# Combine stage of a macaron block: shared-expert down products split into two pairs at two places

**Profiler page.** One profiled execution on the slowest core, in us unless ns is written; L12 is line 12 of the kernel. 1 busy time (PEld: TensorE's weight loads), 2 busy tenths in 40 slices (PEclk: granted clock), 3 DMA queues, 4 the chain that ended last, 5 costly groups with the idle time before them and its releaser, 6 DMA issues. The chain is left out here.

```text
span 1321.8 us, 37860 instructions
## 1 busy us (share of the span) xinstructions
PE 1144.1 (87%) x14036; PEld 850.7 (64%) x14036; DVE 953.6 (72%) x2205; ACT 775.6 (59%) x1882; POOL 526.9 (40%) x738
## 2 busy tenths in 40 slices
PE   1875999988849979999999999998968589998985
PEld 1664999967738834455555555543946489997874
DVE  6666666656778969888888888980875956664765
ACT  1644666662225625788888888887446356665521
POOL 0642444345634431332233233242435154443564
PEclk9976999989979977999999999999969689998989
DMA  7421444422255671222222222200244034443443
GB/s 209 129 82 41 134 131 133 120 77 75 81 175 180 214 171 35 65 67 64 60 68 68 63 64 68 76 4 5 94 146 146 1 113 132 132 132 93 118 125 117
DMA packets 100985, 132.36 MB, mean 100 GB/s; under 512 B 20252, under 2 KB 85724, under 8 KB 100828
## 3 DMA queue, kind: packets, MB, share of 16 engines
q1 hardware_dynamic: 79324, 86.07, 22.4%
q0 software_dynamic: 13056, 35.67, 10.1%
q10 hardware_dynamic: 8448, 8.39, 1.9%
HBM read 81.35 MB, written 48.23 MB: 98 GB/s over the span
## 5 line engine op out<-in xcount | busy, mean ns | idle before, releaser
L1775 ACT ACTIVATE s_PR<-s_ps_b 128x512 f32<-128x512 f32 (+3 forms) x768 | 328.3, 499 | 98.3 <-PE s_ps_b L1891 91.2
L1796 DVE TENSOR_REDUCE s_MX<-s_ps_a 128x1 f32<-128x512 f32 (+15 forms) x640 | 338.5, 591 | 38.1 <-PE s_ps_a L1867 34.8
L1891 PE MATMUL s_ps_b<-QO,KO 99*32 99x512 bf16 (+3 forms) x3072 | 226.2, 329 | 9.5 <-DMA QO<-s_NMS 7.3
L1746 POOL TENSOR_SCALAR_AFFINE_SELECT s_PR<-s_PR 128x256 f32<-128x256 f32 x256 | 103.7, 408 | 283.4 <-ACT s_PR L1775 282.7
L821 POOL DMA_INDIRECT f_XG<-xn_scratch,f_tok_u x144 | 136.4, 947 | 197.7 <-PE f_ps_x L917 139.1
L1867 PE MATMUL s_ps_a<-KO,QO 96*32 96x512 bf16 (+15 forms) x3072 | 202.2, 325 | 0.0
L1032 POOL DMA_INDIRECT f_YG<-y_scratch,f_slots_u x128 | 127.3, 995 | 109.5 <-DVE X L1143 42.0
L1908 PE MATMUL s_ps_o<-s_PR,s_VG 128*17 128x512 f32 (+3 forms) x1536 | 159.4, 489 | 0.5 <-POOL s_PR L1746 0.2
L927 PE MATMUL f_ps_u<-f_W,f_xh 128*128 x576 | 153.5, 349 | 0.0
L1891 PEld LDWEIGHTS s_ps_b<-QO,KO 99*32 99x32 bf16 x3072 | 79.8, 95 | 87.0 <-ACT s_PR L1775 57.6
L949 PE MATMUL f_ps_y<-f_W,f_hh 112*128 (+1 forms) x576 | 121.1, 303 | 1.6 <-DVE f_hh L881 1.4
(11 more groups left out here) (229 smaller groups left out, 2596.0 us busy)
## 6 DMA issues: line engine op xcount, KB each, us to landing
y_scratch<-f_YS SPq DMA_DIRECT2D x144, 128.0 KB
qk_scratch<-p_QK SPq DMA_DIRECT2D x32, 384.0 KB, 3.1
QO<-qk_scratch SPq DMA_DIRECT2D x96, 128.0 KB, 3.1
KO<-qk_scratch SPq DMA_DIRECT2D x96, 128.0 KB, 3.0
xn_scratch<-f_XN ACTq DMA_DIRECT2D x16, 512.0 KB, 3.8
f_RAW<-in_w_up SPq DMA_DIRECT2D x16, 352.0 KB, 3.3
X<-in_x SPq DMA_DIRECT2D x4, 1024.0 KB, 9.5
x_scratch<-X SPq DMA_DIRECT2D x1, 4096.0 KB
```

The source lines that it names most:

```text
L1746: nc.gpsimd.affine_select(out=tile, in_=tile, compare_op=ALU.is_ge, fill=0.0, base=0, pattern=[[0, 2], [1, P]], channel_multiplier=-1)\
L1775: nc.scalar.activation(PR[:, u // 2 % SLOTS, u % 2, 0:W - lo], ps_b[u % RING][:, lo:W], ACT.Exp, scale=SCALE).then_inc(exp_done, 1)
L1796: nc.vector.tensor_reduce(MX[:, src, s:s + halves, m], ps_a[slot][:, 0:halves * keys].rearrange("p (s n) -> p s n", s=halves), AX.X, ALU.m ...
L1891: last = nc.tensor.matmul(ps_b[u % RING][strip, lo:W], KO[k][0:RM, h, i * P + strip.start:i * P + strip.stop], QO[k][0:RM, h, hf * W + lo: ...
```

**Starting point.**

| | us |
|---|---|
| median of three runs | 1329.24 (1328.7 to 1335.25) |
| the profiled execution | 1323.48, its span 1321.8 |
| TensorE busy in 1240 to 1260 us | 20.00 of 20.00 |
| VectorE, ScalarE, GpSimd busy in the same | 14.26, 6.14, 13.77 |
| last up product of the second layer begins | 1305.34 |
| last down product begins, ends | 1313.56, 1313.84 |
| last add on VectorE ends | about 1319.1 |

**Computes.**

```python
def ffn(xn):                       # xn = layernorm(x), 4096 x 256
    scores = sigmoid(xn @ gate_w.T)            # 8 experts
    topk_w, topk_idx = top_k(scores, 2)
    topk_w = topk_w / (topk_w.sum(-1) + 1e-20) * 2.5
    shared_out = silu(xn @ shared_wg.T) * (xn @ shared_wu.T) @ shared_wd.T   # width 352
    h = silu(einsum('td,efd->etf', xn, exp_wg)) * einsum('td,efd->etf', xn, exp_wu)
    all_out = einsum('etf,edf->etd', h, exp_wd)
    picked = all_out[topk_idx, arange(T)[:, None]]
    return shared_out + (topk_w[..., None] * picked).sum(1)

x = x + 0.5 * ffn(layernorm(x))
x = x + attention(layernorm(x))
x = x + 0.5 * ffn(layernorm(x))
```

**Patch.** A window's downs are issued as two pairs of 18 matmuls. The first pair of window w-1 still stands behind the second chunk's up products of window w, the second pair now behind the third chunk's. VectorE's two shared adds move with them: the first from behind the second chunk's low part to behind the third's and one routed add, the second into the window after. For the last window the downs are written in another order: the first tile of both pairs takes its first two chunks before the last chunk's low part is waited for, and the rest follows. The number of matmuls stays the same.

```diff
--- before.py
+++ after.py
@@ -1116,18 +1116,17 @@
 
             routed_so_far, shared_so_far, counted = [0], [0], [0]
 
-            def add_shared(w):
-
-                for pair in range(2):
-                    n = 2 * w + pair
-                    t = T0 + 2 * n
-                    if t < routed_so_far[0]:
-                        dve.wait_ge(added, min(t + 2, routed_so_far[0]))
-                    dve.wait_ge(y_done, n + 1)
-                    x_t = X[:, t:t + 2, :]
-                    nc.vector.scalar_tensor_tensor(x_t, ps_y[pair][:, :].rearrange("p (i d) -> p i d", i=2), HALF, x_t,
-                                                   ALU.mult, ALU.add).then_inc(shared_added, 1)
-                shared_so_far[0] = T0 + 4 * (w + 1)
+            def add_shared(w, pair):
+
+                n = 2 * w + pair
+                t = T0 + 2 * n
+                if t < routed_so_far[0]:
+                    dve.wait_ge(added, min(t + 2, routed_so_far[0]))
+                dve.wait_ge(y_done, n + 1)
+                x_t = X[:, t:t + 2, :]
+                nc.vector.scalar_tensor_tensor(x_t, ps_y[pair][:, :].rearrange("p (i d) -> p i d", i=2), HALF, x_t,
+                                               ALU.mult, ALU.add).then_inc(shared_added, 1)
+                shared_so_far[0] = t + 2
 
             def add_routed():
                 t = routed_so_far[0]
@@ -1164,23 +1163,27 @@
                 if w >= 1:
                     add_routed()
                 h_low(w, 0)
+                if w >= 2:
+                    add_shared(w - 2, 1)
                 add_routed()
                 statistics(2)
                 gated_h(w, 1)
                 h_low(w, 1)
                 add_routed()
-                if w >= 1:
-                    add_shared(w - 1)
                 statistics(2)
                 gated_h(w, 2)
                 h_low(w, 2)
                 add_routed()
+                if w >= 1:
+                    add_shared(w - 1, 0)
                 add_routed()
                 statistics(2)
+            add_shared(NW - 2, 1)
             while routed_so_far[0] < NT - 2:
                 statistics(1)
                 add_routed()
-            add_shared(NW - 1)
+            for pair in range(2):
+                add_shared(NW - 1, pair)
             while routed_so_far[0] < NT:
                 statistics(2)
                 add_routed()
@@ -1212,19 +1215,36 @@
                                                 xs[x][:, w % 2, c, :], start=i == 0, stop=i == 5)
                     last.then_inc(up_done, 1)
 
-            def down(w):
+            def down(w, pair):
                 pe.wait_ge(hl_done, HC * (w + 1))
-                plan = split_passes(HC)
+                if w >= 1:
+                    pe.wait_ge(shared_added, 2 * w + pair - 1)
+                for i in range(2):
+                    down_chunks(w, pair, i, range(HC))
+                last_down[0].then_inc(y_done, 1)
+
+            last_down = [None]
+
+            def down_chunks(w, pair, i, chunks):
+                at = (2 * pair + i) * P
+                for m in chunks:
+                    used = CHUNKS[m][1]
+                    for n, (a, b) in enumerate(((0, 0), (0, 1), (1, 0))):
+                        last_down[0] = nc.tensor.matmul(
+                            ps_y[pair][:, i * D:(i + 1) * D], hs[a][0:used, w % 2, m, at:at + P], WS[b][0:used, m, :],
+                            start=m == 0 and n == 0, stop=m == HC - 1 and n == 2, skip_group_check=True)
+
+            def last_downs(w):
+
+                pe.wait_ge(hl_done, HC * w + HC - 1)
                 for pair in range(2):
-                    if w >= 1:
-                        pe.wait_ge(shared_added, 2 * w + pair - 1)
-                    for i in range(2):
-                        at = (2 * pair + i) * P
-                        for n, (m, a, b) in enumerate(plan):
-                            used = CHUNKS[m][1]
-                            last = nc.tensor.matmul(ps_y[pair][:, i * D:(i + 1) * D], hs[a][0:used, w % 2, m, at:at + P],
-                                                    WS[b][0:used, m, :], start=n == 0, stop=n == len(plan) - 1)
-                    last.then_inc(y_done, 1)
+                    pe.wait_ge(shared_added, 2 * w + pair - 1)
+                    down_chunks(w, pair, 0, range(HC - 1))
+                pe.wait_ge(hl_done, HC * w + HC)
+                for pair in range(2):
+                    down_chunks(w, pair, 0, range(HC - 1, HC))
+                    down_chunks(w, pair, 1, range(HC))
+                    last_down[0].then_inc(y_done, 1)
 
             transpose_window(0)
             for w in range(NW):
@@ -1233,9 +1253,11 @@
                     transpose_window(w + 1)
                 up(w, 1)
                 if w >= 1:
-                    down(w - 1)
+                    down(w - 1, 0)
                 up(w, 2)
-            down(NW - 1)
+                if w >= 1:
+                    down(w - 1, 1)
+            last_downs(NW - 1)
 
 
 def attention(nc, S, X, ST, MV, ident, w_qkv, b_qk, b_v, w_out, b_out):
```

**Effect.** The edit hardly moved the run time (+0.39%).

The changed kernel took 1334.98 us (1327.61 to 1339.47, 32 runs) against 1328.33 us (1321.47 to 1340.73, 32 runs) of the kernel before: a ratio of 1.0039, 95% interval 1.0020 to 1.0057. Timed twice more, beside the kernel before and each time on another chip, it gave 1.0030 (0.9999 to 1.0061) and 1.0036 (1.0006 to 1.0067). By these ratios the change costs 4 to 5 us. A few executions fall in a slower state and are left out of the ratios, which are not the quotients of the two medians either and can differ from them by 0.002.

A forecast was written before the change was run, and what follows sets the result against it. TensorE was taken to bound the middle, which gains nothing; earlier low part, later last downs and VectorE's late last adds move each layer's end by -1 to +1 us, giving 1329 us, range 1323 to 1335.

The forecast's parts named there:

- moves the end of each layer by -1 to +1 us: End of the two combine stages: the forecast's net effect of the change, -1 to +1 us in each layer.
- TensorE bounds the middle: Middle of the combine stage: TensorE busy 20.00 of 20.00 us, same matmuls, so moving 18 of 36 downs fills nothing.
- 18 downs move into TensorE's idle time at the end: Before the last low part: the fifth window's second pair, about 2.2 us, goes into 3.52 us of TensorE idle.
- the last downs would wait for a routed add and a shared add: Behind the last low part: first pair waits for routed add (0.95) and shared add (0.65), starting at about 1310.2.
- the sum: End of stage: low part ends about 1308.6, pairs start about 1310.2 and 1311.8, last down ends about 1315.4, not 1313.84.
- the length of the last downs: End of stage: some 0.12 us per down; the second pair's 6 and the other 24 take 3.6 us.
- the half clock: Last downs: longer wait drops TensorE's clock, VectorE 2 to 4 us later in both layers, 1336 us; slower chance 0.07.
- VectorE's late start on its last adds: End of stage: VectorE took up its last shared adds only at 1315.60, with the first pair ready, the second nearly.

**Why the forecast of no change was wrong.**

The forecast was 1329 us with 83% on a change within 0.5%, by the argument that the change leaves the middle of the stage as it is and moves the end of each layer by -1 to +1 us. The kernel took 1334.98 us, 0.39% slower (0.20 to 0.57%), and 0.30 and 0.36% slower when timed again. It stayed within 0.5% and at the edge of the range of 1323 to 1335 us, but the loss of 4 to 5 us is real.

The main cause is the order of the last work of the combine stage. The last window's 36 downs need two PSUM banks, and VectorE's adds that free them were moved behind the last low part and behind routed adds; in the new order of those downs, 12 that need only the first bank stand behind the wait for the second. With the two adds moved forward and all else as changed, the kernel took 1333.76 us beside the changed kernel's 1338.56, which takes back the 4.8 us and leaves a ratio to the kernel before of 1.0011 (0.9982 to 1.0041), and 0.9983 on another chip. With the adds left late but the last downs in their old order it took 1329.64 us beside 1333.21, which takes back 3.6 us. That the order there holds the loss is shown by these two; through which wait it costs the time is in part argued from the traces, and what speaks against the account is said at the end.

Step by step:

- That TensorE bounds the middle, and the same matmuls there cost the same, came out nearly right, though TensorE was the bound less firmly than one window of 20.00 busy of 20.00 us says: from 1218 to 1305 us it was busy for 81.05 of 87.00 us. With the middle alone changed the ratio was 1.0013 (0.9991 to 1.0034): no loss that can be told from noise.
- That 18 downs move into TensorE's idle time at the end was right as a move, but brought little. In the three traces of the changed kernel the last low part ended 5.5 us behind the last up product on average, against 4.1 us in the kernel before. So of the 2.2 us taken from ahead of the last ups 1.4 was given back: ScalarE and VectorE, and not TensorE, set when the last low part is there. In the second layer the last silu alone was 5.0, 2.4 and 6.8 us late.
- That the last downs would wait for a routed add and a shared add was right: they began 1.7 us behind the low part in all three traces of the changed kernel, as the sum had it.
- The first wrong term is the length of the last downs. The sum took 0.12 us for each and put the last one 6.8 us behind the low part. It measured 10.3 and 7.6, 11.5 and 9.0, 10.2 and 8.1 us, 9.4 on average, against 6.1 and 4.6 before. For the second layer, for which it was made, the sum is 1.4 us short, for the first 3.8. After 4.2 to 5.8 us of idle (once 2.2 and then 3.5 us) TensorE's downs came every 0.21 us instead of 0.12: the granted clock over the last 36 downs was 0.67 and 0.70 of full speed in the first trace, where it had been 0.72 and 1.00. The forecast named the half clock only as the way to a slower time of 1336 us, with a small chance, though its own row of the first layer had a down at that clock.
- A second part of that term is the first layer. There the second bank's add also stands behind two statistics, and in two of three traces behind 1.04 and 2.31 us that no engine explains, so TensorE stopped a second time, for 1.59 and 3.53 us. The sum was made from the second layer alone and used twice.
- The step on which the forecast of no change rested, and which failed, was that VectorE's late start on its last adds would hide the later downs. In the kernel before, that wait of 2.97 us had no engine as its cause and ran beside the downs. In the changed kernel it did not come back at that place; VectorE waited 2.4 to 3.5 us for TensorE, and of the 4.1 us by which the last down came later behind the low part 2.7 showed. From the last low part to the last routed add the kernel before took 10.1 us on average, the changed one 12.8. With the last ups as the mark and the 2.2 us taken off, that makes 14.2 and 16.1 us: 1.9 us a layer, 3.9 us in both, beside 4.0 to 6.7 us between the medians. But the same count gives 15.9 us a layer with the two adds moved forward, which lost nothing against the kernel before, so it does not prove where the time went.

The Trainium skill, in "TensorE: Matmul & The Clock Gate", Part 1: The HAM clock gate (the "warmup" mystery), says that TensorE's clock is gated by how busy the engine has lately been, with two states, half and full. The traces agree: after 4.94 us of idle the last downs came every 0.21 us and, 6.8 us later, every 0.12 us.

What stays open, first, is why the end alone does not lose as much. With the last window as in the changed kernel and the middle windows as before, the kernel ran 3.4 us faster than the changed kernel (1335.14 beside 1338.56 us), though the way from the last low part to the last routed add was 7.0 us longer in both layers together. By the means the end alone (timed twice) costs 0.5 and 2.0 us and the middle alone 1.1, each give or take 2 to 3, and the whole change about 5; whether the two parts simply add, the runs cannot tell. Part of the difference is the last silu of the second layer, which came 2.4 to 6.8 us late in all three traces of the changed kernel and late in neither trace of the end alone. It goes with the middle windows in which the second pair of downs stands behind the third chunk's ups: it was 1.1 to 5.6 us late in the five other traces with that middle too, two of them of the kernel with the adds moved forward, which loses nothing. Why it is late was not shown.

Second, a longer wait for the banks, behind all routed adds but two, did not cost more (1332.50 beside 1333.21 us). In the first layer it joined two stops of TensorE into one and the last down ended sooner (9.4 us behind the low part and not 11.5), in the second it ended later (12.1 and not 9.0). So the length of the wait for the first bank is not the measure of the cost; that the end of the last down is, fits, but was not tested.

Third, instructions that start late for no reason in the profile move more time than the change does. Added up over both combine stages, ScalarE's silus were 24.5, 33.8 and 41.2 us late in the three traces of the changed kernel, each from another chip, and the two stages took 219.8, 225.2 and 231.7 us with the same code. A rival that no run excludes is therefore that each edit gains or loses by where the late instructions fall, and not only by the waits in the source. Against it stands that the two edits that shorten what the last downs wait for both gained, and the one that lengthens it did not.

**What to carry to other kernels.**

Before work is moved off a full engine into its idle time at the end of a stage, look at what that last work waits for: here the buffers were freed by adds that moved along with it, behind the very step that ends the idle. Put what frees a buffer ahead of unrelated work in its engine's order, and behind a wait write first the work that needs only what is already there. Charge the work behind a long idle at the slow clock: of the last 36 downs 13 to 33 came at the slow rate, in the six ends of stage traced for the changed kernel. And time a small loss with many runs before looking for it in one pair of traces: two traces of one kernel, on two chips, differed here by 12 us in the stages that were changed, and the loss was 5.

**What the runs showed of the hardware.**

ScalarE's silu started late at the same instruction again and again, and which one depended on the order of the other engines' work, though ScalarE's own order was never changed. Late is counted from the moment when its input and ScalarE were both ready. With the split middle the first silu of the third window in the first layer was 8.7 to 9.3 us late in all eight traces, on several chips; with the middle of the kernel before, the last silu of the second window was 5.4 to 6.0 us late in all three. ScalarE's timelines: the changed kernel, then the kernel before.

```profile
301.59 0.58 ACT L1067 ACTIVATE f_H<-f_ps_u 96x512 f32<-96x512 f32 x1
...
314.08 0.60 ACT L1067 ACTIVATE f_H<-f_ps_u 128x512 f32<-128x512 f32 x1 [9.04 <-remote]
```

```profile
306.76 0.59 ACT L1067 ACTIVATE f_H<-f_ps_u 96x512 f32<-96x512 f32 x1 [6.02 <-remote]
```

During such a wait TensorE too got its matmuls one at a time; TensorE's timeline of the changed kernel, with idle time ahead of single up products of one group, for which nothing is to be waited:

```profile
306.97 0.39 PE L1214 MATMUL f_ps_u<-f_xh,f_WUl 128*128 128x512 f32 x1 [0.33 <-issue]
308.40 0.39 PE L1214 MATMUL f_ps_u<-f_xh,f_WUl 128*128 128x512 f32 x1 [0.57 <-issue]
310.54 0.39 PE L1214 MATMUL f_ps_u<-f_xh,f_WUl 128*128 128x512 f32 x1 [1.02 <-issue]
```

The profile does not say what holds two engines at once. It is a candidate that instructions arrive late, since the stage is one long stretch of code; the page lists transfers of kind instruction. But the traces speak against it in its plain form. None of these transfers was recorded during the long wait of any of the eleven traces: in the changed kernel it ran from 305.0 to 314.1 us, and the nearest transfers began at 292.9 and 321.6. Ahead of the late last silu of the second layer there was one, and it was over 2.2 to 6.4 us before the silu began.

```profile
q8 instruction: 115, 1.88, 0.6%
```

The Trainium skill, in "Runtime: NRT & Kernel Launch", Instruction fetch mechanics, says that an engine's instruction memory is refilled by its own transfers in blocks of 16 KiB and that crossing a block is mostly hidden. The size agrees for these (1.88 MB in 115 transfers is 16.3 KB each); 42 more, on another queue, have half that size. That the waits above are refills that were not hidden, no run shows.
